# Scan of a Mamba-like layer on eight cores: scores and state products in row tiles of 64x128, scores behind the y groups

## The diff under test

c is kept in one tile row pair instead of two zero-padded copies (one ScalarE copy of 128x512 instead of two of 64x512), the bf16 copy of the state likewise (one GpSimd copy of 128x512 for each half of the state instead of two with a 0/1 factor). The score products and the products of state and c run on rows 0 to 63 for one head and on rows 64 to 127 for the other, alternately and into different banks. The four y groups come in the order 0, 2, 1, 3; both groups of a pair are issued together, state products of both first, then the products with mg, each group behind its own wait. Both score groups of the next step come behind the four y groups, issued together; the transpose Bt moves behind the z group of the step.

```diff
@@ -33,6 +33,7 @@
 NFILL = 4
 LEAD = 4
 NRING = 3
+YORDER = (0, 2, 1, 3)
 
 SEM_NAMES = (
     "cload0 cload1 cst zero wf0 wf1 wf2 wf3 wsg wdt_ld wst0 wst1 wst2 "
@@ -332,7 +333,7 @@
 
 
 KF_AT, KF = _places((("conv_w", KI * KCONV), ("conv_b", KI), ("gn_w", KI), ("gn_b", KI),
-                     ("d_param", HEADS), ("half", 2), ("b_dt", HEADS), ("log_a", HEADS),
+                     ("d_param", HEADS), ("b_dt", HEADS), ("log_a", HEADS),
                      ("trif", 128), ("rest", 2)))
 KB_AT, KB = _places((("ident", 128), ("sel", NSUB * HEADS)))
 
...
@@ -59,9 +60,9 @@
             out += [("Bt", m, 1)] + fill[0][0]
         else:
             out += [("D", m, su, 0), ("D", m, su, 1)]
-            out += ([("Bt", m, su + 1)] if nxt else []) + fill[su][0]
-        out += [("Y", m, su, 0), ("Y", m, su, 1)] + ([("G", m, su + 1, 0)] if nxt else [])
-        out += [("Y", m, su, 2), ("Y", m, su, 3)] + ([("G", m, su + 1, 1)] if nxt else [])
+            out += fill[su][0] + ([("Bt", m, su + 1)] if nxt else [])
+        out += [("Y", m, su, j) for j in YORDER]
+        out += [("G", m, su + 1, 0), ("G", m, su + 1, 1)] if nxt else []
         out += fill[su][1]
         if su + 2 < NSUB:
             out.append(("xt", m, su + 2))
...
@@ -92,7 +93,7 @@
         if kind == "x" and 0 < m < NM - 1 and 4 <= ot < 12:
             out.append(("L1h", m + 1, (ot - 4) // 2, ot % 2))
         if kind == "x" and m > 0:
-            out += {12: [("Bt", m - 1, 0)], 13: [("G", m - 1, 0, 0)], 14: [("G", m - 1, 0, 1)],
+            out += {12: [("Bt", m - 1, 0)], 13: [("G", m - 1, 0, 0), ("G", m - 1, 0, 1)],
                     15: [("D", m - 1, 0, 0), ("D", m - 1, 0, 1)]}.get(ot, [])
         if kind == "x" and ot in (4, 10) and m > 0:
             out.append(("xt", m - 1, ot // 10))
...
@@ -319,7 +320,7 @@
         return "su", 4 * r + 2 * a[2] + 2
     if kind == "E":
         return "esv", NE[s] + 1
-    return "ye", 4 * r + a[2] + 1
+    return "ye", 4 * r + YORDER.index(a[2]) + 1
 
 
 def _places(widths):
...
@@ -392,7 +393,7 @@
         eb = ST("eb", [128, NSUB * 1024], BF16)
         mg = ST("mg", [128, 1024], BF16)
         S = ST("S", [128, 4 * HD], F32)
-        Sb = ST("Sb", [128, 2 * HEADS * HD], BF16)
+        Sb = ST("Sb", [128, 2 * 4 * HD], BF16)
         dtp = ST("dtp", [128, NSUB * HEADS], F32)
         dtx = ST("dtx", [128, NSUB * HEADS], F32)
         dts = ST("dts", [128, NSUB * HEADS], F32)
...
@@ -693,8 +693,8 @@
                     if m % NCB == 0 and su == 0:
                         if m > 0:
                             e.wait_ge(sem["pc"], NSMALL[("Y", m - 1, 3, 3)] + 1)
-                            e.wait_ge(sem["sb"], 4 * NSUB * m)
-                        e.memset(Sb[:, 0:HEADS * HD], 0.0).then_inc(sem["sz0"], 1)
+                            e.wait_ge(sem["sb"], 2 * NSUB * m)
+                        e.memset(Sb[:, 0:4 * HD], 0.0).then_inc(sem["sz0"], 1)
                 elif kind == "D":
                     _, m, su, d = s
                     r = NSUB * m + su
...
@@ -702,16 +702,10 @@
 
                         e.wait_ge(sem["pc"], NSMALL[("Y", (r - 1) // 4, (r - 1) % 4, 3)] + 1)
                     e.wait_ge(sem["sz0"], m // NCB + 1)
-                    for p in range(2):
-                        e.wait_ge(sem["su"], 4 * r + 2 * d + 2)
-
-                        e.tensor_scalar(
-                            out=cols(Sb, 2 * HEADS * HD,
-                                     ((r + 1) % 2 * HEADS + 4 * d + p) * HD, 2, 2 * HD, HD),
-                            in0=S[:, 2 * d * HD:(2 * d + 2) * HD].rearrange(
-                                "p (a b) -> p a b", a=2),
-                            scalar1=half[:, p:p + 1], scalar2=1.0, op0=ALU.mult, op1=ALU.mult
-                        ).then_inc(sem["sb"], 1)
+                    e.wait_ge(sem["su"], 4 * r + 2 * d + 2)
+                    lo = ((r + 1) % 2 * 4 + 2 * d) * HD
+                    e.tensor_copy(out=Sb[:, lo:lo + 2 * HD], in_=S[:, 2 * d * HD:(2 * d + 2) * HD]
+                                  ).then_inc(sem["sb"], 1)
                 elif kind == "yl":
                     i = s[1]
                     if i == 0:
...
@@ -905,37 +899,49 @@
                     mm.then_inc(sem["pc"], 1)
                 elif kind == "G":
                     _, m, su, hb = s
-                    e.wait_ge(sem["cp"], 8 * (m + 1))
-                    pb = smallbank(s)
-                    for hq in range(4):
-                        lo = hq * CH + su * SUB
-                        c0 = (2 * hq + hb) * CH + su * SUB
-                        mm = e.matmul(pb[:, hq * 128:(hq + 1) * 128], bf[:, lo:lo + SUB],
-                                      cp[:, c0:c0 + SUB],
-                                      start=True, stop=True)
-                    mm.then_inc(sem["pc"], 1)
+                    if hb == 1:
+                        e.wait_ge(sem["cp"], 4 * (m + 1))
+                        for g in range(4):
+                            lo = g * CH + su * SUB
+                            for p in range(2):
+                                mm = e.matmul(
+                                    smallbank(("G", m, su, p))[:, g * 128:(g + 1) * 128],
+                                    bf[64 * p:64 * p + 64, lo:lo + SUB],
+                                    cp[64 * p:64 * p + 64, lo:lo + SUB],
+                                    start=True, stop=True)
+                                if g == 3:
+                                    mm.then_inc(sem["pc"], 1)
                 elif kind == "Y":
                     _, m, su, j = s
                     r = NSUB * m + su
-                    e.wait_ge(sem["mgd"], 2 * r + j // 2 + 1)
                     if j == 0:
                         e.wait_ge(sem["ctm"], 4 * (m + 1))
                         e.wait_ge(sem["sz0"], m // NCB + 1)
                         if r > 0:
-                            e.wait_ge(sem["sb"], 4 * r)
-                    pb = smallbank(s)
-                    for q in range(4):
-                        t = 4 * j + q
-                        h = t // 2
-                        sl = pb[:, q * 128:(q + 1) * 128]
-                        x0_ = su % 2 * INNER + t * 128
-                        e.matmul(sl, xtm[:, x0_:x0_ + 128], mg[:, h * 128:(h + 1) * 128],
-                                 start=True, stop=False)
-                        s0 = (r % 2 * HEADS + 2 * (h % 4) + h // 4) * HD + (t % 2) * 128
-                        lo = (h % 4) * CH + su * SUB
-                        mm = e.matmul(sl, Sb[:, s0:s0 + 128], ct[:, lo:lo + SUB],
-                                      start=False, stop=True)
-                    mm.then_inc(sem["pc"], 1)
+                            e.wait_ge(sem["sb"], 2 * r)
+                    if j >= 2:
+                        for q in range(4):
+                            for p in range(2):
+                                t = 4 * (j - 2 + 2 * p) + q
+                                g = t // 2 % 4
+                                s0 = (r % 2 * 4 + g) * HD + (t % 2) * 128
+                                lo = g * CH + su * SUB
+                                e.matmul(
+                                    smallbank(("Y", m, su, t // 4))[:, q * 128:(q + 1) * 128],
+                                    Sb[64 * p:64 * p + 64, s0:s0 + 128],
+                                    ct[64 * p:64 * p + 64, lo:lo + SUB],
+                                    start=(q == 0), stop=False)
+                        for p in range(2):
+                            e.wait_ge(sem["mgd"], 2 * r + p + 1)
+                            for q in range(4):
+                                t = 4 * (j - 2 + 2 * p) + q
+                                h = t // 2
+                                x0_ = su % 2 * INNER + t * 128
+                                mm = e.matmul(
+                                    smallbank(("Y", m, su, t // 4))[:, q * 128:(q + 1) * 128],
+                                    xtm[:, x0_:x0_ + 128], mg[:, h * 128:(h + 1) * 128],
+                                    start=False, stop=(q == 3))
+                            mm.then_inc(sem["pc"], 1)
                 elif kind == "D":
                     _, m, su, d = s
                     r = NSUB * m + su
...
@@ -1105,14 +1111,9 @@
                         func=AF.Exp).then_inc(sem["esv"], 1)
                 elif kind == "c":
                     _, m, i = s
-                    if m == 0 and i == 0:
-                        e.wait_ge(sem["zero"], 2)
                     e.wait_ge(sem["big"], NBIG[s] + 1)
-                    for p in range(2):
-                        p0 = 64 * p
-                        e.activation(out=cp[p0:p0 + 64, (2 * i + p) * CH:(2 * i + p + 1) * CH],
-                                     in_=bigbank(s)[p0:p0 + 64, :], func=AF.Copy
-                                     ).then_inc(sem["cp"], 1)
+                    e.activation(out=cp[:, i * CH:(i + 1) * CH], in_=bigbank(s)[:],
```

(15 more changed lines are left out.)

## The program it belongs to

```python
x = x + 0.5 * ffn(layernorm(x), sign(weight))
u = layernorm(x)
xs = silu(causal_conv(u @ Wx.T, conv_w) + conv_b)         # 2048 wide, 8 heads x 256
z = u @ Wz.T
b, c = xs @ Wb.T, xs @ Wc.T                               # 8 heads x 64 each
dt = softplus(xs @ Wdt.T + b_dt)
state = exp(dt * a) * state + (dt * b)[..., None] * xs    # step by step in time
y = (c * state).sum(over the 64 of the state) + d_param * xs
x = x + (groupnorm(y) * silu(z)) @ Wout.T
x = x + 0.5 * ffn(layernorm(x), sign(weight))
```

## Where the time went without the edit

| | before |
|---|---|
| time, median of 3 (lowest, highest) | 2797.66 us (2750.34, 2825.07) |
| profiled execution, its own time | 2687.18 us |
| its span, slowest core | 2685.6 us |
| spans of the eight cores | 2653.9 to 2685.6 us |
| granted TensorE clock, mean of a core | 0.986 to 0.991 |
| TensorE matmul busy | 2534.2 us (94%) |
| VectorE busy | 1905.4 us (71%) |
| ScalarE busy | 1382.6 us (51%) |
| GpSimd busy | 543.8 us (20%) |
| chain that ended last | PE 56%, DVE 19%, DMA 11%, issue 7%, ACT 3% |

### Its profile

How to read it: one execution, slowest core, us unless ns; L and a number is a source line. 1 busy time by engine, 2 the same in 40 slices (tenths; PEclk the granted TensorE clock), 3 DMA queues, 4 the chain that set the end, 5 groups by cost and what they waited for, 6 DMA issues and landing times.

```text
span 2685.6 us, 52427 instructions; the slowest of 8 cores (2653.9 to 2685.6 us)
## 1 busy us (share of the span) xinstructions
PE 2534.2 (94%) x15336; PEld 1263.4 (47%) x15336; DVE 1905.4 (71%) x3427; ACT 1382.6 (51%) x2686; POOL 543.8 (20%) x1109
## 2 busy tenths in 40 slices
PE   4999999998999999999999999999878999999999
PEld 2445454544545454554545454454533444444444
DVE  4567768685877778687777868687567676676665
ACT  3575656564655656565565656566543332332330
POOL 2123222232222222232222222222220000000000
PEclk9999999999999999999999999999988999999999
DMA  8965666757566656647555564645765766756644
GB/s 147 201 140 136 145 132 142 156 123 154 138 152 158 142 130 151 168 124 166 144 126 136 138 151 133 162 128 140 219 182 162 231 190 187 239 178 210 214 131 126
DMA packets 431237, 425.15 MB, mean 158 GB/s; under 512 B 328304, under 2 KB 361200, under 8 KB 421232
## 3 DMA queue, kind: packets, MB, share of 16 engines
q1 hardware_dynamic: 395680, 251.89, 37.1%
q0 software_dynamic: 35280, 169.92, 25.0%
HBM read 222.54 MB, written 159.38 MB: 142 GB/s over the span
## 4 chain that ended last, share of the span: by engine, by line
PE 56%; DVE 19%; DMA 11%; issue 7%; ACT 3%; SPq 2%; DVEq 1%; POOL 1%; ACTq 0%; POOLq 0%
PE pb L862 15%; PE pb L848 14%; PE pb L803 12%; DVE acc L1263 12%; PE pb L831 8%; DMA xtm<-sp_xc 3%; DMA sp_x<-xb 3%; PE pb L932 2%; DVE bs L1196 2%; PE pb L936 2%; DMA wr<-sp_wbc 1%; SPq L582 1%; DVE bs L1153 1%; ACT acc L1033 1%; DMA uF<-ut 1%
## 5 line engine op out<-in xcount | busy, mean ns | idle before, releaser
L1263 DVE SCALAR_TENSOR_TENSOR acc<-xp,kfc,acc 128x512 f32<-128x512 bf16 x768 | 571.6, 749 | 124.3 <-ACT acc L1033 45.5
L803 PE MATMUL pb<-uF,wx 128*128 128x512 bf16 x2048 | 478.4, 382 | 29.9 <-ACT acc L1033 18.0
L803 PE MATMUL pb<-uF,wz 128*128 128x512 bf16 x2048 | 485.3, 380 | 0.0
L831 PE MATMUL pb<-xc,wr 128*128 128x512 bf16 x2048 | 456.4, 382 | 17.2 <-DMA wr<-sp_wbc 17.2
L848 PE MATMUL pb<-wf,xtm 128*128 128x512 bf16 x1536 | 352.6, 379 | 0.5 <-DVE xb L1250 0.4
L803 PEld LDWEIGHTS pb<-uF,wx 128*128 128x128 bf16 x2048 | 199.4, 98 | 282.6 <-issue 51.5
L831 PEld LDWEIGHTS pb<-xc,wr 128*128 128x128 bf16 x2048 | 199.0, 98 | 250.4 <-issue 25.3
L803 PEld LDWEIGHTS pb<-uF,wz 128*128 128x128 bf16 x2048 | 193.8, 98 | 221.1 <-issue 14.6
L862 PE MATMUL pb<-wz,xc 128*128 128x512 bf16 x1024 | 225.1, 382 | 5.6 <-DVE xc L1452 5.6
L862 PE MATMUL pb<-wz,wx 128*128 128x512 bf16 x1024 | 228.1, 384 | 1.8 <-DVE wx L1452 1.8
L1044 ACT ACTIVATE xc<-acc 128x512 bf16<-128x512 f32 x256 | 161.0, 629 | 128.2 <-DVE acc L1263 126.1
(11 more groups left out here) (144 smaller groups left out, 3135.5 us busy)
## 6 DMA issues: line engine op xcount, KB each, us to landing
wr<-sp_wbc POOLq DMA_DIRECT2D x120, 512.0 KB, 6.0
sp_xc<-xc SPq DMA_DIRECT2D x64, 512.0 KB, 3.6
sp_y<-xc SPq DMA_DIRECT2D x64, 512.0 KB, 6.0
sp_z<-zst SPq DMA_DIRECT2D x120, 256.0 KB, 2.2
sp_x<-xb SPq DMA_DIRECT2D x16, 1024.0 KB, 7.9
wx<-sp_y POOLq DMA_DIRECT2D x8, 2048.0 KB, 10.8
wx<-sp_z POOLq DMA_DIRECT2D x8, 2048.0 KB, 9.8
xc<-sp_y POOLq DMA_DIRECT2D x8, 2048.0 KB, 10.2
```

The source lines that it names most:

```text
L803: mm = e.matmul(pb[:], w_[:, lo:lo + 128], uF[:, k * CH:(k + 1) * CH], start=(k == 0), stop=(k == KD - 1))
L831: mm = e.matmul(pb[:], wr[:, lo + k * 128:lo + (k + 1) * 128], xc[m % 2][:, k * CH:(k + 1) * CH], start=(k == 0), stop=(k == KI - 1))
L1263: e.scalar_tensor_tensor(out=acc[ot % 2][:], in0=xp[:, lo + k:lo + k + CH], scalar=cw[:, ot * 4 + k:ot * 4 + k + 1], in1=acc[ot % 2][:], o ...
```

## On the chip

Slower: a run takes 1.6% more time than it did.

The change makes the kernel slower: 1.0161 times the time before, with a 95% interval of 1.0141 to 1.0181, some 43 us of 2680. The time is 2730.77 us, the median of 6 runs, beside 2774.0 us for 6 runs of the kernel before; the medians stand the other way round because several of the runs before were disturbed, and the ratio leaves disturbed runs out.

What follows compares the result with a forecast made beforehand. TensorE, busy 94%, was to gain 42 us, but a loop through VectorE was to bound the step: +20 us over 16 chunks, 4 us back, sum +17 us (0.6%). Predicted 2810 us, between 2735 and 2850, 0.72 for within 2%.

Steps and rivals of the forecast that it cites:

- a second loop through VectorE: In the scan, mg to next btm takes 4.66 us without pause, plus 0.60 us wait; expected to stop the TensorE saving arriving.
- the wait in front of mg: VectorE's wait for scores, 0.60 us before; 0.66 us y products, 0.22 us scores, 0.35 us handing over make 1.25 us.
- Three such steps: Three steps a chunk, each longer at 5.9 us instead of 5.27: 1.9 us more a chunk, over 16 chunks.
- The mis-sized term of the wait: Y products after btm, before the scores: 0.66 us, with row pairs at 0.055 us a pair.
- handing over: Part of VectorE's wait between btm and mg, beside y products and scores: about 0.35 us.
- The 42 us that row tiles were to save in TensorE: Row pairs save 0.44 us of state products and 0.22 us of scores in each of 64 steps; not expected to arrive.
- the 7 and 4 us that the sum gave back: Last y block of each of 16 chunks shorter by 0.44 us; scores beside the x groups give 4 us back.
- +30 us of longer steps and 13 us given back: Longer steps, 1.9 us a chunk; last y block and smaller savings leave +1.3 us, +20 us in all; first scores return 4.
- the second pair of y groups needs the bank that btm frees: In the new order, y products and then scores come after btm, so VectorE waits 1.25 us.
- The strongest way to the other side: VectorE's loop has slack in most chunks; 42 us arrive with some of 18 us y waits for state update: 2745 us.
- The sum: Whole kernel: +20 us over 16 chunks, less 4 us for scores beside the x groups and smaller items: +17 us, 0.6%.

## Looking back

### Why the prediction was right on the side and short on the size

The main cause of the 1.6% is the order of the small groups, not the row tiles (matmuls over 64 of the 128 rows, two at a time). With the old order, and of the change only the unpadded copies of c and the state, the kernel took 1.0001 of the time before. With both score groups together between the pairs of y groups it took 1.010 to 1.011, five kernels alike, in row tiles or full rows, in pairs or singly, with the transpose Bt ahead of the z group or behind it. With the scores behind all four y groups it took 1.014 to 1.016, three kernels. So 1.0% is for putting both scores together between y groups in the order 0, 2, 1, 3. Moving them behind costs 0.3 to 0.5% more in each of three pairs of kernels, all in one direction, though the two intervals of each pair overlap. (The kernels in full rows on the unpadded copies sum two heads in each score and state product, so their output is not the reference's; they measure time alone.)

The idle time of VectorE in front of mg (the scores times the mask, so a wait for scores) and of btm (a wait for the transpose Bt), with TensorE as the releaser, follows the times roughly. It is read from the slowest core. The steps are the second and third distance from btm to btm in a scan, as medians over eight cores and the first 15 scans; the first distance is 11.55 us in all eleven kernels.

| kernel | VectorE waits for scores + for Bt | steps | time / before |
|---|---|---|---|
| before | 29.1 + 0 us | 5.10, 5.24 us | 1 |
| old order, unpadded copies | 30.6 + 0 | 5.09, 5.21 | 1.0001 |
| scores between, Bt ahead, full rows, singly | 60.6 + 0 | 5.50, 5.89 | 1.01 |
| scores between, Bt ahead, full rows, pairs | 60.2 + 0 | 5.50, 5.89 | 1.01 |
| scores between, Bt ahead, row tiles | 58.4 + 0 | 5.33, 5.82 | 1.01 |
| scores between, Bt behind z, full rows | 48.8 + 19.6 | 6.21, 6.21 | 1.0106 |
| scores between, Bt behind z, row tiles | 40.1 + 25.0 | 6.04, 6.04 | 1.0114 |
| scores behind, Bt behind z, full rows | 87.7 + 2.2 | 6.29, 6.29 | 1.0139 |
| scores behind, Bt ahead, row tiles | 82.6 + 0 | 6.12, 6.12 | 1.015 |
| the change | 80.9 + 3.3 | 6.12, 6.12 | 1.0161 |
| the change, 8 changes of tile for 2 | 130.3 + 12.0 | 8.69, 7.27 | 1.0364 |

Point by point:

- That a second loop through VectorE would eat the gain was right. It was forecast that the wait in front of mg would grow from 0.60 to 1.25 us and the step from 5.27 to 5.9 us; they grew to 1.60 and 6.12 us. Three such steps in 16 chunks, as the forecast had it, are 3 x 0.85 x 16 = 41 us, against 43 us measured and 41 us by the start of the last btm. In the traces two of the three are distances between btm and btm: they grew by 17 and 12 us in 15 scans, mean of eight cores. The third wait comes behind the last btm of a scan, and the stretches from there to the first btm of the next scan grew by 12 us in all. The loop runs as forecast: btm frees the bank of the second pair of y groups, behind it come the scores, behind them mg, the update of the state and the next btm.
- The mis-sized term of the wait is the second pair of y groups, forecast as 0.66 us, with 0.055 us for two row-tiled products, and measured as 0.88 us. The rate was right, 0.026 us for each row-tiled product; what was missing is 0.11 us for each change between row-tiled and full matmuls, twice in a pair of y groups. With six more changes for each pair, in an otherwise equal list of matmuls, a pair took four slices of 0.38 us and the kernel was 2% slower still, a part of it by a lower granted clock (0.973 to 0.979 instead of 0.985 to 0.989). The Trainium skill, TensorEngine Tiling (Array Packing), Key Properties, states that a change of tiling mode drains TensorE; the trace agrees, with 0.11 us each.
- The rest of the wait is handing over, set at 0.35 us for three of them: from the end of btm to the first product passed 0.16 us, and from the first score to the start of mg 0.57 us, of which 0.22 us were set down for the scores. That is 0.51 us.
- The 42 us that row tiles were to save in TensorE did not arrive, and with them the 7 and 4 us that the sum gave back for a shorter last y block and shorter first scores: the stretch that holds both, from the last btm of a scan to the next scan, grew by 12 us. The forecast had +30 us of longer steps and 13 us given back; measured were +41 us up to the last btm, with nothing given back. With full rows in the same place the kernels took 1.0139 instead of 1.0161, 1.0106 instead of 1.0114 and 1.01 instead of 1.01; none of these differences is outside the intervals. What the tiles do give is small: the first of the two steps is 0.17 us shorter with them in all three pairs (6.12 for 6.29, 6.04 for 6.21, 5.33 for 5.50 us). Their mean granted clock was lower in each pair, by 0.001, 0.002 and 0.004 in the profiled executions; whether that took the gain back was not tested.
- That the second pair of y groups needs the bank that btm frees was right for this order, but it is not the only loop that a new order can close. The four banks go round, and a group waits for the reader of the group four places ahead. With the scores between the pairs and Bt behind z, a loop of 6.04 us ran through z; with Bt ahead, one of 5.82 us waited for ScalarE's copies of y; with the groups issued singly, one of 5.89 us waited for the bank of the second scores. These loops are read from the waits; the last was not taken out by an edit of its own. In the old order, where y groups 0 and 1, scores, y groups 2 and 3, scores take turns, the steps are 5.10 and 5.24 us. The Trainium skill, on the same page, PSUM Bottleneck, says that tiling speeds up TensorE and not the reading of PSUM, which may become the bottleneck; the trace agrees in so far as the second pair waited 0.77 us a step for ScalarE. In full rows and the same order that wait was 0.66 us, so most of it comes from issuing in pairs and not from the tiles.
- The strongest way to the other side, in which the loop through VectorE has slack and 42 us arrive, did not come about: TensorE waited 37.0 us instead of 18.2 us for the update of the state, and 18.6 us instead of 3.0 us for btm.
- The sum forecast 17 us and the kernel lost 43. The time of 2731 us lies below the forecast centre of 2810 us, and 4 us below the lower end of the forecast range, 2735 us, because both were put on the first median before, 2797.66 us; the profiled execution of the same kernel took 2687.18 us.

Left open is how the 1.0% splits between the order 0, 2, 1, 3 of the y groups and the two scores standing together. The kernel in the old order also has the first scores of a scan apart beside the x groups, and one mg buffer; these were not tried by themselves, and row tiles were not tried in the old order.

### What to carry to other kernels

Before matmuls on a busy engine are made shorter, follow the loop of each step through the other engines and through the ring of PSUM banks: here VectorE needs 4.66 of 5.27 us, so a step has 0.6 us of slack, and an order of the groups that makes VectorE wait longer than that between two of its operations lengthens the step. When groups change places in a ring of banks, write down for each group which reader it now waits for; one new pair of neighbours is enough to close a longer loop. Row tiles pay in longer runs, or where TensorE waits behind them anyway: each change to or from them costs 0.11 us, the time of four row-tiled matmuls of 128 columns, so eight of them between full ones gain nothing (0.88 us for a pair of y groups, 0.89 us in full rows).

### What the runs showed of the hardware

Two row-tiled matmuls of 64x128 run side by side, started 0.026 us apart where full ones of the same 128 columns are 0.055 us apart. Each change between the two kinds costs 0.11 us, in either direction (0.38 us for a slice of two row-tiled and two full ones instead of 0.16).

Busy time hides this: the state products went from 131.4 to 51.6 us and the products with mg from 131.3 to 80.3 us, while a pair of y groups went from 0.89 to 0.88 us. Durations of pipelined matmuls overlap, and busy time of a line depends on whether it takes turns with another; only starts on the timeline give the cost.

The granted clock can fall inside a scan once TensorE has waited. In the kernel with the scores between the y pairs, Bt ahead and row tiles TensorE idled 1.16 us and then 0.54 us, and the next stretches, 1319.5 to 1325 us, read:

```profile
1319.50:1321.00 1.50, 0.95 (x16) 0.70 (x16) 1.50 (x4) 0.78 (x3) 0.89 (x2) 1.00 0.00 0
1321.00:1322.00 1.00, 0.40 (x8) 0.28 (x9) 0.19 (x2) 0.86 (x2) 0.33 (x1) 0.91 1.00 350
1322.00:1325.00 3.00, 3.00 (x29) 2.00 (x30) 2.74 (x6) 1.08 (x2) 0.00 (x0) 0.50 0.22 67
```

The columns are busy time of TensorE, its weight loads, VectorE, ScalarE and GpSimd, then the granted clock, the DMA share and GB/s. At 0.50, the level of 1.2 GHz, the engine is busy all of the 3 us. In 10 of the first 15 scans of this core the step from the second btm to the third ran at 1.00 throughout. The mean clock of the eight cores was 0.988 before and 0.987 after the change, so this is not the cause of the 1.6%.
